# One block for the output projection and the feed-forward stage of a transformer layer

### What does this kernel compute?

```python
x = layernorm(x + attention(x))            # attention ends in  out @ w_o.T + b_o
t = x.reshape(b * l, 1024)[:, perm].reshape(b * l, 16, 64)
t = einsum('bhd,hdm->bhm', t, up)          # up   (16, 64, 256)
t = gelu(t, approximate=False)
t = einsum('bhm,hmd->bhd', t, down)        # down (16, 256, 64)
t = t.reshape(b * l, 1024)[:, unperm]
x = layernorm(x + t)                       # both norms over the 1024 features
```

### Which lines change?

`mix` and `feed` become one function with one block, so that the barrier between them is gone. The norm of the last projection chunk (7) runs in FFN chunk 0 and 1 at the places where the FFN's own norm of the chunk before runs in later chunks. The scatter of projection chunk 6 is issued in FFN chunk 0, that of chunk 7 in FFN chunk 1. FFN inputs share the buffers `z` of the projection (with `first` as the fourth), the two norms share one set of squares, root and PSUM, the down weights are loaded into `up_room` in the last projection chunk, and the split of the up weights comes earlier in that chunk.

```diff
-def mix(nc, x_chunks, att_o, ..., x1, up, att, up_room, up_hi, up_lo):
+def mix_and_feed(nc, x_chunks, att_o, ..., x1, up, perm, down, out):
...
+        w_dn = up_flat[0].rearrange("p (h m d) -> p h m d", h=FH, m=MT)
+        ps_u = ps[:, :, :].rearrange("p (m h) t -> p m h t", m=MT)
+        ps_d = ps_i
...
+        last = Norm(nc, ctx, ones[:, :], 2, z_added, 2, sb("norm_total_2", [P, 2, PIECE, CH], F32), like=norm)
+        LAST = NCH - 1
+        TILES = 4 + NCH * KT
+        A_USED = (NCH + 1) * KT
+        def x_of(c):
+            return z[:, (c % XS + 1) % ZS, :, :] if c % XS else first[:, :, :]
...
 sync:
                 if not more:
                     sp.wait_ge(a_split, NCH * KT)
-                    sp.dma_start(att[:, :, :], x1[0]...).then_inc(next_in, DMA)
+                    sp.dma_start(first[:, :, :], x1[0]...).then_inc(next_in, DMA)
+                    sp.wait_ge(up_split, 1)
+                    sp.dma_start(w_dn, down).then_inc(down_in, DMA)
+            def load_later(c):
+                sp.wait_ge(stored[c % ZS], (c // ZS + 1) * KT * DMA)
+                if c >= XS:
+                    sp.wait_ge(out_stored[c % XS], c // XS * KT * DMA)
+                else:
+                    slot = (c + 1) % ZS
+                    sp.wait_ge(stored[slot], len(range(slot, NCH, ZS)) * KT * DMA)
...
 scalar:
             chunks(act, chunk, ZS, 1, 1)
-            for i in range(NPIECE):
-                norm.act_square(act, NCH - 1, behind, i)
-            norm.act_root(act, NCH - 1)
+            act.wait_ge(next_in, DMA)
+            act.wait_ge(a_used, A_USED - KT // 2)
+            upper(0, range(NPIECE - 1))
+            for c in range(NCH):
+                for i in range(KT):
...
+                    if i in (3, 4):
+                        squares(c, (2 * i - 6, 2 * i - 5))      # c == 0: of the projection's last chunk
+                    if i == 7:
+                        if c:
+                            last.act_root(act, c - 1)
+                        else:
+                            norm.act_root(act, LAST)
...
 gpsimd:
             chunks(pool, chunk, ZS, 1, 1)
-            norm.pool_z(pool, NCH - 1, z[:, (NCH - 1) % ZS, :, :], [KT - 1])
-            for n in (NCH - 2, NCH - 1):
-                scatter(n, n % ZS)
+            for c in range(NCH):
+                if c:
+                    last.pool_z(pool, c - 1, x_of(c - 1), [NPIECE - 1])
+                else:
+                    norm.pool_z(pool, LAST, z_last, [KT - 1])
+                if c >= 2:
+                    scatter_out(c - 2)
+                else:
+                    scatter(c + LAST - 1, (c + LAST - 1) % ZS)
+                if c:
+                    last.pool_squares(pool, c - 1)
+                else:
+                    norm.pool_squares(pool, LAST)
+                last.pool_z(pool, c, x_of(c), range(1, NPIECE - 1))
...
 vector:
+                    if not more and m == 1:
+                        dve.wait_ge(up_hi_done, 1)
+                        dve.tensor_tensor(up_lo[:, :, :], up_room[:, :, :], up_hi[:, :, :].bitcast(F32), ALU.subtract).then_inc(up_split, 1)
...
             chunks(dve, chunk, ZS, 1, 1)
-            add_tile(NCH - 1, KT - 1, behind)
-            norm.dve_centre(dve, NCH - 1, behind)
-            scale(NCH - 1, behind)
+            lower(0, (0,))
+            add_tile(LAST, KT - 1, z_last)
+            lower(0, range(1, NPIECE - 1))
+            for c in range(NCH):
+                if c:
+                    add_down(c - 1, KT - 1)
...
+                if c == 1:
+                    norm.dve_invert(dve, LAST)
...
 tensor:
-            norm.pe(pe, NCH - 1, 0)
-            norm.pe_squares(pe, NCH - 1)
+            pe.wait_ge(up_split, 1)
             for c in range(NCH):
                 for i in range(KT):
                     up_pair(c, i)             # c == i == 0: waits for tile_used, TILES - 2 * (MT - 1 - m)
...
-                    if c and i == 2:
-                        norm.pe(pe, c - 1, 0)
-                    if c and i == 7:
-                        norm.pe(pe, c - 1, 1)
+                    if i in (2, 7):
+                        if c:
+                            last.pe(pe, c - 1, i // 7)
+                        else:
+                            norm.pe(pe, LAST, i // 7)
```

More of the change, by code:

```diff
@@ L878, with __init__ @@
 class Norm:
-    def __init__(self, nc, ctx, ones, number, added, ahead, width):
+    def __init__(self, nc, ctx, ones, number, added, ahead, total, like=None):
         def sem(name):
             return ctx.enter_context(nc.semaphore(f"{name}_{number}"))
[L888 to L894, removed]
+        self.ones, self.added, self.ahead, self.total = ones, added, ahead, total
+        self.width = total.shape[2]
+        self.adds = KT // self.width - 1
+        if like is None:
+            self.squares = ctx.enter_context(nc.sbuf_tensor("norm_squares", [P, KT, CH], F32))
+            self.root = ctx.enter_context(nc.sbuf_tensor("norm_root", [P, CH], F32))
+            self.eps = ctx.enter_context(nc.sbuf_tensor("norm_eps", [P, 1], F32))
+            self.psum = ctx.enter_context(nc.psum_tensor("norm_psum", [P, 2, CH], F32))
+        else:
+            self.squares, self.root, self.eps, self.psum = like.squares, like.root, like.eps, like.psum
         self.tallied = [sem("norm_tallied_z"), sem("norm_tallied_squares")]
@@ L1007, in sem @@
             return ctx.enter_context(nc.semaphore(name))
+        MT = FM // P
+        XS = 4
+        first = sb("first", [P, KT, CH], F32)
+        att = first
+        up_room = sb("up_room", [P, KT, FM], F32)
+        up_hi = sb("up_hi", [P, KT, FM], F32R)
+        up_lo = sb("up_lo", [P, KT, FM], F32R)
         up_flat = [w[:, :, :].rearrange("p k m -> p (k m)") for w in (up_room, up_hi, up_lo)]
@@ L1014, in mix @@
         sums = up_flat[0][:, KT * P:KT * P + CH]
-        a_hi = sb("a_hi", [P, KT, CH], F32R)
-        a_lo = sb("a_lo", [P, KT, CH], F32R)
+        w_dn = up_flat[0].rearrange("p (h m d) -> p h m d", h=FH, m=MT)
+        t_hi, t_lo = (w[:, :, :].rearrange("p k d -> p (k d)").rearrange("p (s k t) -> p s k t", s=2, k=KT) for w in (w_hi, w_lo))
         z = sb("z3", [P, ZS, KT, CH], F32)
@@ L1050, in mix @@
         next_in = sem("next_in")
-        norm = Norm(nc, ctx, ones[:, :], 1, tile_used, 4, 1)
+        norm = Norm(nc, ctx, ones[:, :], 1, tile_used, 4, sb("norm_total_1", [P, 2, 1, CH], F32))
+        down_in = sem("down_in")
+        out_at_in = sem("out_at_in")
+        out_at_ready = sem("out_at_ready")
+        later_in = [sem(f"later_in{i}") for i in range(XS)]
+        t_hi_done = sem("t_hi_done")
+        t_split = sem("t_split")
+        up_ready = sem("up_ready")
+        gelu_done = sem("gelu_done")
+        down_ready = sem("down_ready")
+        z_added = sem("z_added")
+        out_stored = [sem(f"out_stored{i}") for i in range(XS)]
+        with ExitStack() as mixing:
+            a_hi = mixing.enter_context(nc.sbuf_tensor("a_hi", [P, KT, CH], F32R))
+            a_lo = mixing.enter_context(nc.sbuf_tensor("a_lo", [P, KT, CH], F32R))
+        act_out = sb("act_out", [P, 2, MT, 2, CH], F32)
+        last = Norm(nc, ctx, ones[:, :], 2, z_added, 2, sb("norm_total_2", [P, 2, PIECE, CH], F32), like=norm)
+        out_rows = out.rearrange("c d t -> (c d) t")
+        LAST = NCH - 1
+        z_last = z[:, LAST % ZS, :, :]
+        TILES = 4 + NCH * KT
+        A_USED = (NCH + 1) * KT
+        def x_of(c):
+            return z[:, (c % XS + 1) % ZS, :, :] if c % XS else first[:, :, :]
         block = ctx.enter_context(nc.Block())
@@ L1099, in chunk @@
                     sp.wait_ge(a_split, NCH * KT)
-                    sp.dma_start(att[:, :, :], x1[0].rearrange("(k p) t -> p k t", p=P)).then_inc(next_in, DMA)
+                    sp.dma_start(first[:, :, :], x1[0].rearrange("(k p) t -> p k t", p=P)).then_inc(next_in, DMA)
+                    sp.wait_ge(up_split, 1)
[7 more added lines that the diff above has]
+                    sp.wait_ge(stored[slot], len(range(slot, NCH, ZS)) * KT * DMA)
+                for i in range(NPIECE):
+                    sp.dma_start(norm.piece(x_of(c), i),
+                                 x1[c, i * PIECE * P:(i + 1) * PIECE * P, :].rearrange("(k p) t -> p k t", p=P)).then_inc(later_in[c % XS], DMA)
             chunks(sp, chunk, ZS, 1, 1)
-            sp.wait_ge(next_in, DMA)
-            for i in range(ZS):
-                sp.wait_ge(stored[i], len(range(i, NCH, ZS)) * KT * DMA)
+            for c in range(1, NCH):
+                load_later(c)
+            for i in range(XS):
+                sp.wait_ge(out_stored[i], NCH // XS * KT * DMA)
         @block.scalar
@@ L1121, in chunk, with upper, gelu, squares @@
                     norm.act_root(act, c - 1)
[L1122 to L1125, removed]
-            chunks(act, chunk, ZS, 1, 1)
-            behind = z[:, (NCH - 1) % ZS, :, :]
-            for i in range(NPIECE):
-                norm.act_square(act, NCH - 1, behind, i)
```

(198 more changed lines are left out.)

21 lines of the change are left out of this document (11 added, 10 removed).

### What does the profiler show before the change?

One profiled execution on the slowest core, in us unless ns is written; L12 is line 12 of the kernel. 1 busy time (PEld: TensorE's weight loads), 2 busy tenths in 40 slices (PEclk: granted clock), 3 DMA queues, 4 the chain that ended last, 5 costly groups with the idle time before them and its releaser, 6 DMA issues. The chain is left out here.

```text
span 3363.6 us, 51147 instructions
## 1 busy us (share of the span) xinstructions
PE 3231.5 (96%) x18554; PEld 1944.8 (58%) x18554; DVE 2320.0 (69%) x4766; ACT 1601.9 (48%) x3017; POOL 2085.5 (62%) x1455
## 2 busy tenths in 40 slices
PE   8999996999999999999999999999999899996996
PEld 6888885555555555555555555555553588873442
DVE  4323223888888888888888888888886466653886
ACT  3111110456666656666666656666666222114874
POOL 2444443477777777777777777777777345553776
PEclk9999997899999999999999999999999899998998
DMA  5443444010110110110110110110111434323231
GB/s 173 142 131 118 128 118 129 30 49 30 52 50 28 52 52 27 52 52 27 52 52 27 51 52 27 52 52 27 52 30 48 147 143 155 120 85 138 101 126 75
DMA packets 158587, 256.65 MB, mean 76 GB/s; under 512 B 46624, under 2 KB 55072, under 8 KB 156544
## 3 DMA queue, kind: packets, MB, share of 16 engines
q1 hardware_dynamic: 147840, 219.81, 21.4%
q0 software_dynamic: 10496, 33.57, 2.6%
HBM read 153.71 MB, written 98.57 MB: 75 GB/s over the span
## 5 line engine op out<-in xcount | busy, mean ns | idle before, releaser
L663 ACT ACTIVATE probs<-ps_s 128x512 f32<-128x512 f32 (+3 forms) x2560 | 1196.8, 542 | 848.1 <-PE ps_s L827 686.3
L713 POOL TENSOR_TENSOR pairs<-probs 128x1024 f32<-128x1024 f32 (+2 forms) x640 | 1231.5, 1944 | 440.1 <-ACT probs L663 392.0
L741 DVE TENSOR_REDUCE part_max<-ps_m 128x1 f32<-128x512 f32 x1536 | 1000.3, 684 | 82.0 <-PE ps_m L817 81.7
L827 PE MATMUL ps_s<-q_st,k_st 98*128 98x512 f32 (+3 forms) x2560 | 990.6, 400 | 10.5 <-ACT probs L663 6.5
L817 PE MATMUL ps_m<-k_st,q_st 96*128 96x512 f32 (+3 forms) x2560 | 908.5, 378 | 24.7 <-DMA q_st<-qk_halves 21.4
L827 PEld LDWEIGHTS ps_s<-q_st,k_st 98*128 98x128 f32 x2560 | 485.8, 190 | 561.4 <-ACT probs L663 258.1
L838 PE MATMUL ps_o<-probs,v_st 128*32 128x512 f32 (+3 forms) x5120 | 604.6, 544 | 1.9 <-POOL probs L697 1.9
L737 DVE CUSTOM_DVE_ANT_0 ps_m<-ps_m,causal 128x128 f32<-128x128 f32 (+3 forms) x1024 | 496.0, 498 | 128.8 <-PE ps_m L817 126.1
L817 PEld LDWEIGHTS ps_m<-k_st,q_st 96*128 96x128 f32 x2560 | 492.5, 194 | 112.5 <-issue 21.6
L847 PE MATMUL ps_m<-pairs,ones 128*32 128x512 f32 (+1 forms) x2560 | 307.3, 552 | 1.0 <-POOL pairs L713 1.0
L291 DVE SCALAR_TENSOR_TENSOR prod<-ps_qk,bqk,trig 128x512 f32<-128x512 f32 x160 | 109.0, 743 | 265.8 <-PE ps_qk L323 153.4
(11 more groups left out here) (111 smaller groups left out, 3466.3 us busy)
## 6 DMA issues: line engine op xcount, KB each, us to landing
qk_halves<-halves SPq DMA_DIRECT2D x160, 256.0 KB
q_st<-qk_halves SPq DMA_DIRECT2D x64, 512.0 KB, 4.8
q_st<-qk_halves SPq DMA_DIRECT2D x64, 256.0 KB, 3.4
att_o<-o_sb SPq DMA_DIRECT2D x64, 256.0 KB, 2.4
z<-x_chunks SPq DMA_DIRECT2D x8, 2048.0 KB, 13.9
x_in<-x_chunks SPq DMA_DIRECT2D x7, 2048.0 KB, 12.0
first<-att_o SPq DMA_DIRECT2D x7, 2048.0 KB, 8.6
x<-x SPq DMA_DIRECT2D x24, 512.0 KB, 6.8
```

Source lines behind the costliest of these rows:

```text
L663: act.activation(probs[:, x % RING, j, off:CH], ps_s[:, n % SB, off:CH], ACT.Exp, scale=HD ** -0.5).then_inc(exp_done, 1)
L713: pool.tensor_tensor(pairs[:, x // 2 % 2, heads, off:CH], probs[:, (x - 1) % RING, heads, off:CH], probs[:, x % RING, heads, off:CH], ALU. ...
L741: dve.tensor_reduce(part_max[:, j, t, g:g + 1], ps_m[:, bank, 0:w], AX.X, ALU.max).then_inc(m_used, 1)
L827: pe.matmul(ps_s[:, n % SB, off:CH], k_st[0:ROWS + 2, p % 2, kt * P:(kt + 1) * P], q_st[0:ROWS + 2, c, j, off:CH], start=True, stop=True). ...
```

### How fast was the old version?

| | |
|---|---|
| median of three runs | 3363.02 us (3359.39 to 3370.1) |
| the profiled execution: time, span | 3365.32 us, 3363.6 us |
| mean granted TensorE clock | 0.977 |
| busy TensorE (matmul) | 3231.5 us, 96% |
| busy VectorE, ScalarE, GpSimd | 2320.0 (69%), 1601.9 (48%), 2085.5 (62%) us |

### What happened to the run time?

Run time went down by 0.9%.

| | before | after |
|---|---|---|
| median | 3363.98 us (3359.39 to 3370.1, 4 runs) | 3334.57 us (3329.39 to 3338.32, 4 runs) |
| ratio, 95% interval | | 0.991 (0.9895 to 0.9926) |
| the profiled execution: time, span | 3365.32 us, 3363.6 us | 3334.67 us, 3332.9 us |

What follows compares the result with a forecast made beforehand. TensorE was taken to bound where the change acts, after a 39 us pause on the path that sets the end. -38.5 - 1.5 + 1.9 + 1.6 + 0.7 = -35.8 us took 3363.0 to 3327 us, range 3320 to 3338.

Steps and rivals of the forecast that it cites:

- TensorE's pause between the last projection matmul and the first FFN matmul: Between projection and FFN: the first FFN matmul follows the last projection matmul by about 0 to 1 us, -38.5 us.
- a reload of the FFN's input: Between projection and FFN: counted with norm, scatter and barrier in the 39 us; chunk 0's input is already in memory.
- The clock: FFN chunk 0: first two upward groups took 2.93 and 2.70 us, later ones 1.6; TensorE now stays busy, -1.5 us net.
- a table load: FFN chunk 0: still delays the second upward group; already netted in the -1.5 us.
- its two sums: Moved norm on TensorE: a two-tile sum took 1.91 us; two one-tile sums add 1.9 us.
- a wait at the second: End of FFN chunk 0: square additions should be done by its last tile, at about 26 us; +0.7 us allowed.
- Chunk 1 was to slow from 31.5 to 33.1 us: FFN chunk 1: GpSimd now scatters there too, so it should run at the later period, 33.1 us: +1.6 us.
- one way to a slower kernel: Chunks after the first: GpSimd's scatters, additions and late loads stretch each to 38.5 us, giving 3366 us; slower: chance 0.02.
- the tail after the last chunk: After the last FFN chunk: said to be unchanged, with no time added to the sum.
- The seven additions of its squares: Moved norm, FFN chunk 0: take about 10 us (six took 8.46), starting some 15 us into the chunk.

### Why was the prediction right on the pause and 6 us too high on the gain?

The forecast was 3327 us, within 3320 to 3338, from a sum of -35.8 us; measured were 3334.6 us and -29.4 us by the medians (-30.7 by the traces). The time lies inside the range, which was 18 us wide; the miss is growth for which the sum had no term (5.5 us by the traces), while its own terms together were right within 0.4 us.

The main cause of the gain is that TensorE's pause between the last projection matmul and the first FFN matmul went from 39.39 us to 0.33 us, because the last chunk's norm and both scatters now run beside FFN chunks 0 and 1. The forecast had -38.5 us for this and the traces show -39.06. It also counted a reload of the FFN's input among what filled the pause; the first split of that input began 0.01 us behind the next block's first instruction, so no wait for one shows. Neither half of the change would have given it. One block with the norm put back in series kept a pause of 25.9 us and took 3352.6 us; two blocks with that norm left out kept one of 27.1 us and took 3352.5 us. Each alone shortened the pause by 12 to 14 us, both together by 39, since in two blocks GpSimd's 16 scatters (20 us), of which 8 had run beside the norm, and 5.5 us up to the next block's first instructions come to light as soon as the norm is away.

The clock: chunk 0 was to gain 1.5 us, as it no longer starts slowly, less what a table load still costs. The granted clock was 0.65 across the pause and is 1.00 now, and without the norm's two sums chunk 0 takes 27.3 us where it took 28.37, so the gain was 1.1 us.

What the norm costs where it hides: the forecast had 1.9 us for its two sums and 0.7 us for a wait at the second. The sums take 2.2 us, and there was next to no wait, as the last addition ended at 3056.17 and the sum began at 3056.22. Chunk 0 in all took +1.1 us, and the forecast's three terms for it (-1.5, +1.9 and +0.7 us) also add up to that; this is luck, as each was off by 0.3 to 0.7 us and the errors cancel. With the norm left out of the one block, chunks 0 and 1 were 3.0 us shorter.

Chunk 1 was to slow from 31.5 to 33.1 us because GpSimd now scatters in it, and it took 33.2. The size is right, and the reason is half of it: the scatter costs time because it has to wait. The moved norm's rows are scaled only in chunk 1, so GpSimd stood 3.46 us before it could scatter them, and its additions of the squares began some 3 us later in the chunk. Beside them a VectorE subtraction took 3.86 us, for which TensorE waited 1.10 us, and TensorE waited another 0.46 us for the sum. With the norm back ahead of the FFN and the same scatter at the same place, the subtraction took 1.22 us and chunk 1 took 31.5 us. It also took 31.5 with the scatter put behind the additions. But that move lost 4.5 us over chunks 1 and 2 together, as the first sum of chunk 2 then waited 5.5 us for GpSimd and the matmuls after it ran at the lower clock.

The forecast named one way to a slower kernel, in which GpSimd stretches each of the seven chunks after the first from 33 to 38.5 us. It did not come: chunks 2 to 6 take 164.95 us (164.87 before).

What failed is the step by which nothing outside the place of the change would move (the tail after the last chunk was called unchanged, and the projection chunks had no term at all). Three stretches grew by 5.5 us together:

- The projection, first to last matmul, took 378.65 us instead of 377.01. Its period per chunk rose from 47.29 to 47.60 us with the same matmuls, clock and order. It was 47.60 again in the one-block kernels with the norm serial, with it left out and with the scatter moved; in two blocks with the norm left out the projection again took 377.2 us. 64 unused bytes ahead of the inputs took the two-block kernel from 47.29 to 47.61 and the one-block kernel from 47.60 to 48.19; in the one-block kernel this moved no other buffer that the projection uses. So the new places of the buffers in SBUF slow these matmuls, 2.2 us over seven chunks, part of it hidden here by a quicker start of the first chunk. Which property of an address counts is open. The Trainium skill, "TensorE: Matmul & The Clock Gate", "Wait — 56ns, not 53.3ns?", puts back-to-back matmuls of 512 columns at 215.7 ns from start to start at the full clock. These traces show some 227 to 232 ns by layout at a granted clock of 1.00, for float32r matmuls with a weight load each, and here the measurement decides.
- From chunk 7 to the end took 75.5 us instead of 73.8. The five traces of one-block kernels have 74.4 to 75.8 us there and the three of two-block kernels 73.6 to 73.9, so it belongs to the change. The traces place 1.3 us of the 1.7: from the start of the last output scatter to the end of the span it is 7.8 us in all five one-block traces and 6.5 us in all three two-block ones, and that scatter itself takes 1.0 us in each. So the difference lies in the closing of the block. Why the end of the one block takes longer is open.
- The stages ahead of the projection, whose code is the same, ended 2.15 us later. In the eight traces taken this moment lies between 2639.5 and 2655.9 us, so 2.15 us can't be told from chance. This spread of 16 us is also why the total of a single run can't settle any question of 2 us here.

GpSimd beside VectorE is a contention that the moved norm meets. The seven additions of its squares were put at about 10 us and took 11.5 from start to end. Six of them took 10.03 us beside chunk 0 where they had taken 8.46: four took 1.3 us each as before, and the two that overlapped VectorE subtractions of two tiles in SBUF took 2.1. The Trainium skill, "SBUF — State Buffer", "SBUF: two separate sides", says that the two engines share a port pair that one instruction holds to its end; the longer additions agree with that, and so does VectorE's subtraction of 3.86 us in chunk 1. The slack in chunk 0 just held it: the last addition ended 0.05 us before the sum began.

### What carries over to other kernels?

Before fusing two stages, list what runs in series in the pause between them (here a norm, then scatters, then the barrier) and ask what comes to light when each is taken away: gains there don't add up, and here neither half gave more than 14 of 39 us. Look also at where in its queue a moved scatter lands and when its rows are ready: ahead of the additions and waiting for its rows it made one chunk 1.7 us longer, behind them it made the next chunk 6.2 us longer, and ahead of them with its rows ready it cost nothing. And when a fusion moves buffers, compare the period of the untouched stages in the two traces, since the same matmuls may run at another pace.

### What did the runs show of the hardware?

The start-to-start time of back-to-back float32r matmuls of 128x512 changed with where the moving operand lies in SBUF: periods of a projection chunk of 192 such matmuls were 47.29, 47.60 and 48.19 us for starts of `a_hi` at bytes 123008, 195776 and 195840 of a partition, and 47.61 for 123072, all at a granted clock of 1.00. Between 195776 and 195840 no other buffer in use had moved. The same layout gave the same period in every trace. Where a VectorE subtraction of two 128x1024 tiles in SBUF and a GpSimd addition overlapped in these traces, one or both grew longer: in one trace the subtraction took 3.86 us instead of 1.22, in another it kept 1.22 us and the addition took 3.41 us instead of 2.4. A GpSimd scatter of 128 rows of 2 KB occupies its queue for 1.27 us, and 16 in a row (20 us) held the barrier longer than VectorE's remaining work did.
